# A four-layer cross-attention and mixture-of-experts stack: the experts of layers 1 and 2 with pairs of token tiles on stationary weights

**Profile.** The page is one execution under the profiler, slowest core; times in us unless marked ns, Lnnn a source line. Parts: engine busy times, 40 slices in busy tenths (PEclk is TensorE's granted clock), DMA queues, the critical chain, the costliest instruction groups (busy, mean ns, idle before and its releaser), DMA issues. The chain is left out here.

```text
span 2093.1 us, 30085 instructions
## 1 busy us (share of the span) xinstructions
PE 1914.3 (91%) x9634; PEld 1278.8 (61%) x9635; DVE 1209.9 (58%) x3245; ACT 711.6 (34%) x1600; POOL 224.9 (11%) x237
## 2 busy tenths in 40 slices
PE   6999889789988899999886889999799999898999
PEld 4666555557766555666575557676556666565664
DVE  5888785656677533333366543444357666767552
ACT  5666652555544210110164211111143444333221
POOL 1100311031011020000232210000211111000000
PEclk9999999999999999999998899999899999999997
DMA  7635003321111212111364454333300000001001
GB/s 219 205 133 174 21 11 112 102 87 58 34 66 51 91 36 63 45 45 43 106 234 161 133 164 117 112 118 111 100 26 26 26 26 26 16 11 31 16 1 40
DMA packets 145526, 167.24 MB, mean 80 GB/s; under 512 B 15353, under 2 KB 124803, under 8 KB 145411
## 3 DMA queue, kind: packets, MB, share of 16 engines
q1 hardware_dynamic: 136658, 144.49, 22.2%
q0 software_dynamic: 8192, 20.98, 3.1%
q10 hardware_dynamic: 560, 0.27, 0.0%
HBM read 110.90 MB, written 50.59 MB: 77 GB/s over the span
## 5 line engine op out<-in xcount | busy, mean ns | idle before, releaser
L1517 DVE COPY a_probsT<-a_t 128x512 f32<-128x512 f32 x320 | 204.6, 679 | 2.3 <-PE a_t L1159 2.0
L1159 PEld LDWEIGHTS a_t<-kept_ident,a_probs 128*128 128x128 f32 x1280 | 140.0, 143 | 103.8 <-issue 66.1
L1159 PE MATMUL a_t<-kept_ident,a_probs 128*128 128x128 f32 x1280 | 180.4, 284 | 22.1 <-DVE a_probsT L1517 21.7
L1143 PE MATMUL a_s<-a_kT,a_qT 32*128 32x256 f32 (+2 forms) x1024 | 183.0, 465 | 9.4 <-ACT a_probs L1297 5.7
L1174 PE MATMUL a_o_bank<-a_probsT,a_v 128*64 128x256 f32 (+1 forms) x1280 | 169.1, 395 | 8.9 <-ACT a_o_raw L1319 8.4
L2604 PE MATMUL r_bank<-r_w,r_xgT 128*128 x312 | 144.4, 607 | 0.0
L2575 PE MATMUL r_bank<-r_w,r_hT 128*128 x624 | 141.2, 379 | 1.0 <-DVE r_hT L2731 1.0
L2649 ACT ACTIVATE r_h<-r_bank 128x512 f32<-128x512 f32 x78 | 46.6, 597 | 278.9 <-DVE r_bank L2724 278.9
L2272 PE MATMUL r_bank<-r_w,r_xgT 128*128 x312 | 140.3, 592 | 0.0
L2575 PEld LDWEIGHTS r_bank<-r_w,r_hT 128*128 128x128 f32 x624 | 118.4, 190 | 33.1 <-issue 19.0
L1291 ACT ACTIVATE a_probs<-a_s,a_negmax 128x512 f32<-128x512 f32 x128 | 86.8, 682 | 145.6 <-DVE a_negmax L1496 145.4
(11 more groups left out here) (342 smaller groups left out, 3251.6 us busy)
## 6 DMA issues: line engine op xcount, KB each, us to landing
slots_in<-a_zeros SPq DMA_DIRECT2D x8, 2048.0 KB
r_w<-in_f_w SPq DMA_DIRECT2D x16, 1024.0 KB, 7.3
r_w<-in_f_w SPq DMA_DIRECT2D x24, 512.0 KB
r_xg<-slots_in SPq DMA_DIRECT2D x82, 128.0 KB, 2.0
slots_out<-r_y SPq DMA_DIRECT2D x78, 128.0 KB, 1.7
f_xT<-in_f_b SPq DMA_DIRECT2D x17, 512.0 KB, 3.7
half_in<-a_zeros SPq DMA_DIRECT2D x8, 1024.0 KB, 9.9
f_xn<-in_f_b SPq DMA_DIRECT2D x16, 512.0 KB, 3.6
```

The costliest lines, as they stand in the source:

```text
L1143: last = nc.tensor.matmul(out, qT[rows, e % 2, m, c, t * P:(t + 1) * P], kT[rows, e % 2, c, :], start=True, stop=True)
L1159: last = nc.tensor.transpose(bank[:, n * P:(n + 1) * P], src, ident[:, :])
L1517: nc.vector.tensor_copy(dst, t_bank(n)[:, :].rearrange("p (k n) -> p k n", k=KT)).then_inc(t_free, 1)
```

**Old kernel.**

- median of 3 runs: 2096.03 us (2094.8 to 2098.61)
- the profiled execution's own time: 2094.86 us
- its span: 2093.1 us
- PE busy: 1914.3 us, 91% of the span
- DVE busy: 1209.9 us, 58%
- ACT busy: 711.6 us, 34%
- POOL busy: 224.9 us, 11%
- DMA, mean over the span: 80 GB/s
- mean granted clock of PE: 0.964

**Task.**

```python
# layer 1: hidden 512, and a shared expert
h1 = jnp.einsum('td,edh->eth', xf, w1)
h3 = jnp.einsum('td,edh->eth', xf, w3)
y = jnp.einsum('eth,ehd->etd', jax.nn.silu(h1) * h3, w2)
out = jnp.einsum('etd,te->td', y, cw)          # cw is nonzero for 2 experts of 8
out = out + jax.nn.silu(xf @ sw1) * (xf @ sw3) @ sw2
# layer 2: hidden 1024, biases
h = jax.nn.gelu(jnp.einsum('nd,edf->enf', u, W1) + b1[:, None, :], approximate=False)
outs = jnp.einsum('enf,efd->end', h, W2) + b2[:, None, :]
out = jnp.einsum('ne,end->nd', gates, outs)
# every layer: x = x + tanh(g_xattn[n]) * attention(layernorm(x)); x = x + tanh(g_ffn[n]) * experts(layernorm(x))
```

**Patch.** In layers 1 and 2 the routed rows are cut into pairs of tiles (256 rows of one expert) and single tiles. Layer 1 has 16 pairs and 7 singles (two pairs, then seven times pair, pair, single); layer 2 has 8 single tiles before the last routing is known, then 12 pairs, then 7 singles. For a pair the weights are the stationary operand (128x128) and the turned rows of both tiles move (256 columns), so that the hidden activations come out with the hidden index on the partitions and are not transposed. In layer 2 the bias of a pair is a column per 128 hidden units, chosen by DVE from a table of all experts' biases and applied by ACT inside the activation. Singles are computed as before.

The first weights are no longer resident: every slot (pair or single) loads its expert's own, 1 MB each, into a ring of 2 slots (layer 1) or 4 slots (layer 2). The slot loops are unrolled. Layer 2's load of the next attention's weights moves from after tile 7 to after slot 8. The table and slot-address computations on DVE are replaced by ones that know of pairs. The openings of the attentions of layers 1 and 3 have their jobs in another order, with work of batch element 1 that doesn't depend on x drawn into them.

```diff
-    1: Experts(1, "swiglu", ..., JOINED, 4, 7, 0),
-    2: Experts(2, "gelu", ..., PAIRS, 4, 6, 8),
+    1: Experts(1, "swiglu", ..., JOINED, 4, 7, 0, 16),
+    2: Experts(2, "gelu", ..., PAIRS, 8, 6, 8, 12),
...
+    WIDTHS = [2] * (cfg.pairs - 2 * SINGLES) + [2, 2, 1] * SINGLES          # layer 1
+        self.widths = [1] * cfg.early + [2] * cfg.pairs + [1] * SINGLES       # layer 2
...
 # layer 1, PE
+            def hidden_pair(j):
+                pe.wait_ge(a_out, j + 1)
+                firsts_landed(j)
+                for m, unit in enumerate(units[j]):
+                    n = unit_entry[unit]
+                    entry_free(n)
+                    for i in range(2):
+                        for k in range(DK):
+                            last = nc.tensor.matmul(b_bank(n)[:, i * 2 * P:(i + 1) * 2 * P],
+                                                    firsts[:, j % RW, i, k, m * P:(m + 1) * P], xgT[:, j % 2, k, :],
+                                                    start=(k == 0), stop=(k == DK - 1))
+                    last.then_inc(b_full, 1)
...
 # layer 2, PE
+                        if WIDTHS[j] == 2:
+                            last = nc.tensor.matmul(bank[:, 0:2 * P], slots.firsts[:, j % RW, k, i * P:(i + 1) * P], xgT[:, j % 2, k, :],
+                                                    start=(k == 0), stop=(k == DK - 1))
+                        else:
+                            last = nc.tensor.matmul(bank[:, :], xgT[:, j % 2, k, 0:P], slots.firsts[:, j % RW, k, i * 512:(i + 1) * 512],
+                                                    start=(k == 0), stop=(k == DK - 1))
...
 # layer 2, ACT
+                    if WIDTHS[j] == 2:
...
+                        nc.scalar.activation(hT[:, j % 2, i, :], bank[:, 0:2 * P], ACT.Gelu,
+                                             bias=route.b1_of[:, at, i:i + 1]).then_inc(h_done, 1)
...
 # the order of the slot loops on PE, both layers
+            for j in range(NS):
+                if j + 1 < NS:
+                    turn_rows(j + 1)
...
+                hidden(j)
...
+                if j >= 1:
+                    output(j - 1)
+                if WIDTHS[j] == 1:
+                    turn_hidden(j)
...
 # layer 2, SP
-            for i in range(EARLY // 2):
-                body(i, 2)
-            pre_next.load(sp)
-            later_pairs(sp, body)
...
+            for j in range(NS):
+                if j == LATE_LOADS:
+                    sp.wait_ge(route.tabled, 1)
+                    sp.wait_ge(route.scattered[LAST % 2], route.rows_sent(LAST))
...
+                if j == EARLY:
+                    sp.wait_ge(b_added, HC * EARLY)
+                    pre_next.load(sp)
...
 # layer 2, SP: the ring of first weights
+    def load_firsts(self, engine, e, j):
+        engine.dma_start(self.firsts[:, j % self.RW, :, :], self.w["w1"][bass.ds(e, 1), :, :].rearrange("o (k p) h -> p (o k) h", p=P)
+                         ).then_inc(self.firsts_in[j % self.RW], 16)
...
 # the attention before layer 2's experts, SP
-                next_weights.load(sp, b - 1)
-                if b <= E // 2:
-                    next_weights.load_second(sp, b - 1)
-            next_weights.load(sp, E - 1)
+                next_weights.load_second(sp, b - 1)
+            next_weights.load_second(sp, E - 1)
+            next_weights.load_columns(sp)
             sp.wait_ge(head.combined, BATCH)
-            for e in range(E // 2, E):
-                next_weights.load_second(sp, e)
+            sp.wait_ge(route.tabled, 1)
+            for j in range(2):
+                e = next_weights.expert_of(route, j)
+                next_weights.load_firsts(sp, e, j)
+                next_weights.load_b2(sp, e, j)
...
 # layer 2, DVE: choosing the bias columns of the pairs
+        for j in range(N):
+            parts = self.b1_parts[:, j % 2, :, :]
+            step(nc.vector.tensor_tensor(parts, b1_columns[:, :, :], self.spread(self.pair_hot[:, j, :], parts.shape[1]), ALU.mult))
+            step(nc.vector.tensor_reduce(self.b1_of[:, j, :], parts, AX_X, ALU.add))
...
 # openings of the attentions of layers 1 and 3
+             [("c", 0, 0), ("k", 0, 0), ("k", 0, 1), ("v", 0, 0), ("x", 0, 0), ("v", 0, 1), ("q", 0, 0), ("q", 0, 1), ("c", 1, 0)],
...
+             [("c", 0, 0), ("rope", 0, 0), ("rope", 0, 1), ("v", 0, 0), ("v", 0, 1), ("c", 1, 0), ("x", 0, 0), ("v", 1, 0),
+              ("q", 0, 0), ("q", 0, 1), ("kl", 0, 0), ("kl", 0, 1), ("v", 0, 2), ("v", 0, 3), ("v", 1, 1)],
```

More of the change, by code:

```diff
@@ L259 @@
     early: int
+    pairs: int
 class Route:
@@ L318, in __init__ @@
                 self.taken = sb("taken", [P, E + 1])
[L319 to L323, removed]
+                self.early_start, self.step_back = (sb(n, [P, E]) for n in ("early_start", "step_back"))
+            entries = cfg.early + cfg.pairs + SINGLES if cfg.pairs else NTAB
+            self.lanes = P if cfg.bias else 1
+            self.table_cmp = sb("table_cmp", [self.lanes, entries, E])
+            self.table_f = sb("table_f", [self.lanes, entries])
+            self.table = sb("table", [1, entries], I32)
+            self.rows = sb("rows", [1, entries], I32)
+            if cfg.pairs:
+                (self.pairs_of, self.pair_start, self.given, self.left, self.single_start, self.pair_shift, self.single_shift) = (
+                    sb(n, [P, E]) for n in ("pairs_of", "pair_start", "given", "left", "single_start", "pair_shift", "single_shift"))
+                self.base_tile = sb("base_tile", [P, E + 1])
+                self.in_pair = sb("in_pair", [P, 2, TILES])
+                if cfg.bias:
+                    self.pair_hot = sb("pair_hot", [P, cfg.pairs, E])
+                    self.pair_expert = sb("pair_expert", [P, cfg.pairs])
+                    self.b1_parts = sb("b1_parts", [P, 2, cfg.hidden // P, E])
+                    self.b1_of = sb("b1_of", [P, cfg.pairs, cfg.hidden // P])
     def open(self, tag, base, first):
@@ L611, in late_y_slots @@
[L611 to L642, removed]
@@ L760, in unit @@
         return u // PAIRS, u % PAIRS, None
+    ALL_PREP = [job for u in range(NU) for job in cfg.prep.get(u, ())]
+    OPENING = cfg.opening or [(kind, 0, n) for kind, n in ALL_PREP]
     def prep_jobs(b, u):
@@ L818, in number @@
             t_at[kind, b, n] = len(t_at)
-    for kind, n in ALL_PREP:
-        number(kind, 0, n)
+    for kind, e, n in OPENING:
+        number(kind, e, n)
     for s in range(STEPS):
@@ L2035, in routed_layer @@
     CLAMPED = "the table is clamped to its last entry when it is made"
+    RX, RB, RW = 3, 3, 2
+    WIDTHS = [2] * (cfg.pairs - 2 * SINGLES) + [2, 2, 1] * SINGLES
+    NS = len(WIDTHS)
+    assert H == 512 and M == 4
+    singles_by = [sum(width == 1 for width in WIDTHS[:j]) for j in range(NS + 1)]
+    entry_of = [cfg.pairs + singles_by[j] if width == 1 else j - singles_by[j] for j, width in enumerate(WIDTHS)]
+    first_row = [P * (at + cfg.pairs if width == 1 else 2 * at) for at, width in zip(entry_of, WIDTHS)]
+    units, entries, unit_entry = [], 0, []
+    for width in WIDTHS:
+        units.append([])
+        for _ in range(M if width == 2 else 1):
+            units[-1].append(len(unit_entry))
+            unit_entry.append(entries)
+            entries += 3 - width
+    entry_unit = [max(n for n, at in enumerate(unit_entry) if at <= e) for e in range(entries)]
+    slot_entries = [unit_entry[units[j][-1]] + 3 - WIDTHS[j] for j in range(NS)]
     ctx = ExitStack()
@@ new lines, in hidden_single @@
+            def hidden_single(j):
+                pe.wait_ge(a_out, j + 1)
+                firsts_landed(j)
+                for i in range(2):
+                    n = unit_entry[units[j][0]] + i
+                    entry_free(n)
+                    for k in range(DK):
+                        last = nc.tensor.matmul(b_bank(n)[:, :], xgT[:, j % 2, k, 0:P], firsts[:, j % RW, i, k, :],
+                                                start=(k == 0), stop=(k == DK - 1))
+                    last.then_inc(b_full, 1)
@@ new lines, in turn_hidden, with output @@
+            def turn_hidden(j):
+                pe.wait_ge(h_done, units[j][0] + 1)
+                if singles_by[j]:
+                    pe.wait_ge(c_out, singles_by[j])
+                for m in range(M):
+                    last = nc.tensor.transpose(c_bank[:, m * P:(m + 1) * P], h[:, m * P:(m + 1) * P], ident[:, :])
+                last.then_inc(c_full, 1)
+            def output(j):
+                e = experts[entry_of[j]]
+                if WIDTHS[j] == 2:
+                    pe.wait_ge(h_done, units[j][-1] + 1)
+                else:
+                    pe.wait_ge(c_out, singles_by[j] + 1)
+                if j >= 2:
+                    pe.wait_ge(d_out, j - 1)
+                elif j == 0:
+                    pe.wait_ge(sy_out, TILES)
+                for t in range(WIDTHS[j]):
+                    for m in range(M):
```

(194 more changed lines are left out.)

928 lines of the change are left out of this document (434 added, 494 removed), and 3 rows, old and new, of the table CFG.

**Estimate beforehand.** PE was taken as the limit in both tile stretches. Savings of 14 + 21 + 3 + 5 + 3 + 4 less 4 us gave 46 us, hence 2050 us, with a range of 2032 to 2068 us.

**After the run.** Faster: a run takes 3.1% less time than it did.

| | before | after |
|---|---|---|
| median | 2093.46 us (10 runs, 2083.07 to 2098.61) | 2023.57 us (10 runs, 2020.56 to 2036.5) |
| ratio to before | | 0.969, 95% interval [0.9662, 0.9719] |
| span of the profiled execution | 2093.1 us | 2019.4 us |
| PE busy, DVE busy in it | 1914.3, 1209.9 us | 1863.1, 1142.1 us |

The kernel became 70 us faster by the medians.

A forecast was written before the change was run, and what follows sets the result against it.

The forecast's parts named there:

- 256-column products with the weights stationary: Tile stages: time goes by columns, about 0.83 ns each, so a pair pays for its products what two tiles paid.
- 14 us in layer 1: Layer 1's tiles: 8 transposes of hidden rows dropped per pair, 16 pairs, saving 14 us.
- 21 us in layer 2: Layer 2's tiles: 16 transposes of hidden rows dropped per pair, 12 pairs, saving 21 us.
- the small terms: Beyond the transposes: gains of 3, 5, 3 and 4 us, less 4 us of new stalls.
- 3 for hand-overs: Between tiles: fewer hand-overs save 3 us.
- 4 for new stalls: Layer 2's early singles need 1 MB more each and DVE has 24 small bias steps: 4 us lost.
- The wait of PE where the late tiles of layer 2 begin: Row loads stand behind the next attention's weights, which now come later: about 5 us saved.
- The start of layer 2's tiles: PE waits for scattered rows; 4 MB of second weights no longer queue there, though 2 MB of first do: 3 us saved.
- The new openings of two attentions: Openings of two attentions should fill some idle time: 4 us saved.
- The strongest way to the other side: Layer 2's first weights arrive late, singles wait 3 to 4 us: 55 us or more lost, about 2105 us; slower 0.04.

**Why the prediction was wrong.**

The main cause of the gain was seen rightly and sized rightly; the forecast failed beside it. The forecast was that PE is the limit in the expert stages of layers 1 and 2, that 256-column products with the weights stationary cost what the 512-column ones did, and that the transposes of the hidden rows leave PE's stream: 14 us in layer 1, 21 us in layer 2. The trace has a pair of layer 2 every 14.25 us where two tiles took 15.96 us, which is 12 x 1.71 = 20.5 us. With as many transposes added back to PE's stream, into banks that nobody reads then, and nothing else changed, the new kernel spent 14.0 us more in layer 1's tiles and 21.8 us more in layer 2's and took 2063.09 us in place of 2023.57. These 35.8 us are half of the 70, and the transposes are the main cause of the gain. The Trainium skill, "TensorE: Matmul & The Clock Gate", under "Wait — 56ns, not 53.3ns?", puts the start-to-start time of warm matmuls at N/2.4 ns plus about 2.5 ns; the float32 records here, at 216 ns for 256 columns, are twice N/2.4 ns plus about that rest, so the trace agrees if a record streams its columns twice, which no run here shows by itself.

The step that failed is the sum of the small terms: 11 us net were forecast beyond the transposes (3 for hand-overs, 5, 3 and 4 for waits and idle time, less 4 for new stalls), but the stages show about 28 us of saved work and waits beyond them, and some 7 us of the measured gain are, by the estimate below, the clock.

- "With fewer hand-overs between tiles I add 3 us." Layer 1 gave 7.8 us beyond its transposes. 5.8 us of it were the turn of a hardware loop, with its address arithmetic, which left PE 0.3 us without work in every second tile: the kernel before with nothing but that loop unrolled needed 229.7 us for layer 1's tiles in place of 235.5. The windows had been read as "busy throughout"; the starts of two tiles in sequence, 5.82 and then 6.16 us apart, show it. Of the other 2 us, 1.6 are two waits among the first tiles before (0.78 us for DVE, 0.81 us for rows) that the trace of the kernel after doesn't have; no run isolated them. Layer 2 had the same loop and an even pitch of 7.98 us; its eight transposes before the turn, 0.87 us, may cover it, which was not tried.
- The wait of PE where the late tiles of layer 2 begin was put at 5 us, and explained by the next attention's weights being loaded there and later after the change. It cost 8.4 us: with the nine loads spread, two at a time, and nothing else but the sync engine's loop unrolled, the kernel before took 318.5 us for layer 2's tiles in place of 326.9. In the trace it is 6.6 us of idle time, and 5.89 us in place of 3.60 us for the first product after it, at a granted clock of 0.54 to 0.60. The explanation was half right: the loads were the cause, but their place was not. Moved two tiles on, the nine loads brought the wait along (326.0 us). The changed kernel, where they still stand in one go, issued the row load behind them 20 us before its rows were wanted, since it asks for rows three slots ahead and slots are long; before, PE already stood when the load was issued. That this margin and not the later place saved it is a reading of the traces; no run tested it. Layer 2's tiles gave 10.1 us beyond the transposes; what the other 1.7 us are is open. The Trainium skill, "DMA: Bandwidth & Descriptors", under "Queues, rings and completion order", says that each DMA engine takes a ring's descriptors in ring order; the row load behind the nine, landing in 6.2 us in place of 2.0, agrees.
- The start of layer 2's tiles was put at 3 us, because PE waits there for scattered rows and 4 MB of second weights no longer stood before them. That wait did not shrink at all: 14.0 us before, 14.2 us after. The attention ahead of it gave 8.0 us, for another reason. With the 4 MB loaded late again the changed kernel lost nothing (129.7 us up to the first tile, against 129.5). With the buffer of normalized rows cut back from eight to four batch elements as well, the stretch took 137.7 us and DVE waited 6.1 us for the scatters that free the buffer, as it had waited 7.0 us before. This one number in the diff, 4 to 8, had been passed over. Among the kernels that hold four the stretch varied by 2.5 us (135.0 to 137.5), so the 8.0 us are the upper end.
- The new openings of two attentions were put at 4 us; the stages that hold them fell by 1.2 and 1.7 us, which is less than the same stages vary with nothing changed in them (785.8 to 790.1 us for the first in the changed kernel and its variants, 450.9 to 453.8 us for the second in the kernel before and its variants). No gain is shown.
- 4 us had been charged for new stalls, from the loads of first weights and 24 small steps on DVE. There were none: PE was busy 25.00 of 25 us with the DMA share at 0.94, and once layer 2's first product had begun PE waited only 0.4 and 1.0 us, once each, for DVE, as in the kernel before. The strongest way to the other side, first weights that arrive late, did not come about: no wait of PE for them stands in the trace.
- The clock was left out. In the profiled execution of before it fell to between 0.50 and 0.71 over the last 30 us and cost 10.4 us that the change did not touch. Runs of one kernel spread with it, 2083 to 2099 us before and 2021 to 2037 us after: among 13 later runs of the kernel before, the one of 2081.85 us had a mean clock of 0.969 and the one of 2099.99 us 0.957. Between the fastest runs of each the difference is 62.5 us, between the medians 70, so that by this estimate some 7 us of the measured gain are the clock. Why more runs of the kernel before meet it is open.

**What to carry to other kernels.**

Where the moving operand is long enough to hide the weight loads, computing a product transposed by exchanging its operands removes the transposes behind it at their full price on a bound PE; count them first. Then look, at each place where PE stops, for what it waits on, and in the issuing engine's timeline for how long before the want it was really issued: a buffer that came free 16 us ahead did not help a load that stood behind a store and nine other loads. Spreading the burst took away a wait that moving it only carried along. Read the pitch of successive tiles, not the busy share, for gaps of a few tenths of a microsecond, and every number in a configuration line of the diff.

**What was not expected of the hardware.**

- The granted clock fell while PE was busy: 5.00 of 5 us busy at a mean of 0.50 to 0.71 (1.00 is 2.4 GHz, 0.50 is 1.2 GHz) over the last 30 us of one execution, right behind windows at 1.00. The same matmuls ran at 1.00 in another execution. The last stage took from 140.9 to 152.7 us in eight profiles of six variants and the two kernels.
- One turn of a hardware loop, with its address arithmetic, cost PE 0.3 us behind four transposes of a tile, and nothing visible behind eight: there the tiles keep an even pitch of 7.98 us.
- Nine loads of 2.6 MB issued in one go took the sync engine 5.5 us to issue, and the 128 KB load behind them took 6.2 us to land, three times its median.
